# One Strassen phase for all products of the normalized input, attention behind it, the second FFN product last

### Which function is being tuned?

```python
xn  = layernorm(x)                                  # x: 16 x 2048 x 2048, per core 2 x 2048 x 2048
q   = xn @ Wq                                       # 2048 x 2048
kvl = xn @ Wkv                                      # 2048 x 512
k, v = kvl @ Wk, kvl @ Wv                           # 512 x 2048 each, 16 heads of 128
mask = (ki <= qi) & ((qi - ki < 128) | (ki < 16))   # window of 128 and 16 persistent keys
attn = softmax(where(mask, q k^T * 128**-0.5, min)) @ v
h   = gelu(xn @ w1 + b1)                            # w1: 2048 x 8192
g   = sigmoid(xn @ router_weight + router_bias)
y   = x + attn @ Wo + xn + g * (h @ w2 + b2)        # w2: 8192 x 2048
```

### What was edited?

- First phase: 168 positions. A position is a group of 256 columns of Wq (8 groups), Wkv (2) or w1 (32) times one token block of 1024 rows, as seven Strassen products of eight matmuls. The weight groups are loaded by GpSimd DMAs that cast f32 to bf16, VectorE makes the sums in SBUF, and the operands of w1 are not stored. For the first two token blocks nine groups are done one token block at a time; then each load serves two blocks, and everything is loaded a second time for blocks 2 and 3. Results go to DRAM (`q_d`, `kvl_d`, `h_d`), and so does `xn + x` (`xp_d`). In the same phase 32 casting loads of w2 are summed and stored as operands (`w2s`), and 24 tiles of Wk, Wv and Wo are cast.
- Second phase: attention, with only key, value and output products beside it. Its result plus `xp_d` goes to `part_d`.
- Third phase: the second FFN product in 16 groups, all by Strassen; the hidden values are loaded from `h_d`, the bias b2 enters as one-row matmuls in the first group of a token block, and GpSimd adds `part_d` to the sum.
- Mask and maximum stay two VectorE instructions, now one right behind the other; the normalization of the iteration before follows them instead of standing between them.

```diff
+class First:
+    def __init__(self):
+        self.visits = []
+        for tb in (0, 1):
+            self.visits += [(n, (tb,)) for n in range(9)]
+        self.visits += [(n, (0, 1)) for n in range(9, N_GRP)]
+        self.visits += [(n, (2, 3)) for n in range(N_GRP)]
...
+        self.ln_at = {t: t - FS for t in range(FS, 2 * FS)}
+        self.ln_at.update({t: 19 + 4 * (t - 2 * FS) for t in range(2 * FS, NT)})
...
+        self.w2_at = {20 + 4 * u: u for u in range(32)}
...
         if p + 1 < NB:
-            n = self.tiles([T_WKV + r for r in range(4)])
-            for j in range(4):
-                halves(("kvl", p + 1, j), "A", n)
...
-                    halves(("q", p + 1, g * 4 + j), "V", n)
...
+    def group_source(n, half):
+        if n < G_KV:
+            w, c = wq_d, n
+        elif n < G_H:
+            w, c = wkv_d, n - G_KV
         else:
+            w, c = w1_d, n - G_H
+        return w[half * 1024:(half + 1) * 1024,
+                 c * 256:(c + 1) * 256].rearrange("(c p) n -> p c n", p=128)
...
+        def ffn1(p):
+            v, n, tb = F.pos[p]
+            x, T, raw, sums = xr[tb % 2], xT[tb % 2], wraw[v % 2], wsum[v % 2]
...
+                if p == F.begin[v]:
+                    if m in (3, 4):
+                        e.wait_ge(l_w[v % 2], 32 * (v // 2 + 1))
+                    else:
+                        e.wait_ge(v_ws, 3 * v + {5: 1, 2: 1, 6: 2, 7: 2, 1: 3}[m])
...
+        for p in range(NPOS):
+            ffn1(p)
         for p, l in P.slots:
...
+        for G in range(NG):
+            for st in range(7):
+                ffn2(G, st)
...
+        def weight_sums(v):
+            x, out = wraw[v % 2], wsum[v % 2]
+            e.wait_ge(l_w[v % 2], 32 * (v // 2 + 1))
+            if v >= 2:
+                e.wait_ge(t_f1, f1_done(F.end[v - 2], 7))
+            e.tensor_tensor(out[:, 0:2].rearrange("q i c n -> q c i n"),
+                            x[:, 0].rearrange("q c (i n) -> q c i n", i=2),
+                            x[:, 1].rearrange("q c (i n) -> q c i n", i=2),
+                            ALU.add).then_inc(v_ws, 1)
...
             if p >= 0 and 0 <= it < N_IT:
-                mask(it)
+                mask_max(it)
             if p >= 0 and 0 <= it - 1 < N_IT:
                 normalize(it - 1)
-            if p >= 0 and 0 <= it < N_IT:
-                row_max(it)
...
+        def store_rows(fb, i, sl):
+            e.wait_ge(v_f2, f2_added(4 * fb + 3, 5 if i else 6, sl // 2 * 4 + 3))
...
+        def store_result(p):
+            v, n, tb = F.pos[p]
+            e.wait_ge(a_f1, f1_event(p, A11))
...
+            e.dma_start(out=dst, in_=hst[p % 2][:].rearrange("p i k t -> p (i k t)")
+                        ).then_inc(st_h[p % 2], 16)
...
+        def load_group(v):
+            if v >= 2:
+                e.wait_ge(v_ws, 3 * (v - 1))
+                e.wait_ge(t_f1, f1_done(F.end[v - 2], 4))
+            for half in range(2):
+                e.dma_start(out=wraw[v % 2][:, half], in_=group_source(F.visits[v][0], half)
+                            ).then_inc(l_w[v % 2], 16)
...
+        def add_base2(n):
...
+            e.wait_ge(l_base2[n % 3], 16 * (n // 3 + 1))
+            e.wait_ge(v_f2, f2_added(4 * fb + Q, F2_ORDER.index(m), k))
+            out = acc[:, 2 * D:2 * D + 2, u, j * 256:(j + 1) * 256]
+            e.tensor_tensor(out, out, base2[n % 3][:], ALU.add).then_inc(g_base, 1)
```

More of the change, by code:

```diff
@@ L122, in __init__, with tiles @@
         self.base += [(NB - 1, sl, pr) for pr in range(2) for sl in range(4)]
[L124 to L129, removed]
+    def tiles(self, p, ids):
         n = len(self.ring)
@@ L146, in unit @@
         return g
[L148 to L169, removed]
     def period(self, p):
         todo = []
[L174 to L180, removed]
         def out(m, subs):
             for sl in range(4):
-                n = self.tiles([T_WO + sl * 4 + r for r in range(4)])
+                n = self.tiles(p, [T_WO + sl * 4 + r for r in range(4)])
                 for s in subs:
-                    halves(("wo", m, sl, s), "V", n)
+                    g = self.unit(("wo", m, sl, s), "V", n)
+                    todo.append((g, 0, 2))
+                    todo.append((g, 1, 2))
                 self.ring_end[n:n + 4] = [len(self.units)] * 4
@@ L322, in build @@
     mvar = [A("mvar%d" % j, [128, 2], F32, 7968 + 32 * j) for j in range(2)]
[L324 to L334, removed]
@@ L427, in build, with x_rows, xp_rows @@
+    v_msk = sem("v_msk")
     t_pT, a_pT, t_av, a_av = sem("t_pT"), sem("a_pT"), sem("t_av"), sem("a_av")
+    l_ring2 = [sem("l_ring2_%d" % j) for j in range(RS)]
+    l_hT = [sem("l_hT%d" % j) for j in range(2)]
+    v_S, t_f2, v_f2 = sem("v_S"), sem("t_f2"), sem("v_f2")
+    l_base2 = [sem("l_base2_%d" % j) for j in range(3)]
+    g_base = sem("g_base")
+    st_y = [sem("st_y%d" % j) for j in range(8)]
+    def x_rows(t):
+        return x_d[t * 128 // S, t * 128 % S:t * 128 % S + 128, :]
+    def xp_rows(t):
+        return xp_d[t // FS, :, :, t % FS, :].rearrange("l p n -> p l n")
@@ new lines, in build, with f1_done, f1_event, f1_bank @@
+    NPOS = len(F.pos)
+    NV = len(F.visits)
+    def f1_done(p, m):
+        return 7 * p + F1_AT[m]
+    A5, A2, A12, A21, A22, A11 = range(1, 7)
+    V12, VY, V21, VU, V22, V11 = range(1, 7)
+    def f1_event(p, i):
+        return 6 * p + i
+    def f1_bank(p, m):
+        return ps_f[(F.slot[p] + F1_BANK[m]) % 8]
+    def tr_bank(t, hf):
+        return ps_f[(F.tr_slot[t] + hf) % 8]
+    def wait_slot_free(e, slot):
+        kind, *what = F.owner[slot]
+        if kind == "set":
+            e.wait_ge(a_set, what[0] + 1)
+        elif kind == "gate":
+            e.wait_ge(a_gate, what[0] + 1)
+        elif kind == "tr":
+            e.wait_ge(a_tr, what[0] + 1)
+        else:
+            p, j = what
+            if j == 3:
+                e.wait_ge(v_f1, f1_event(p, VY))
+            else:
+                e.wait_ge(a_f1, f1_event(p, (A11, A12, A22, None, A21)[j]))
@@ new lines, in wait_bank_left, with wait_results_stored, wait_rows_stored, wait_rows_loaded @@
+    def wait_bank_left(e, b):
+        n = len(F.owner)
+        wait_slot_free(e, max(i for i in range(n - 8, n) if i % 8 == b))
+    def wait_results_stored(e, p):
+        for j in range(2):
+            e.wait_ge(st_h[j], 16 * len(range(j, p + 1, 2)))
+    def wait_rows_stored(e, t):
+        b, use = F.x_buffer(t)
+        e.wait_ge(st_x[b], 16 * (use + 1))
+    def wait_rows_loaded(e, t):
+        b, use = F.x_buffer(t)
+        e.wait_ge(l_x[b], 16 * (use + 1))
+    def wait_all_base_stored(e):
+        for j in range(RB):
+            e.wait_ge(st_part[j], 16 * len(range(j, len(P.base), RB)))
@@ L634, in ffn1, with transposes @@
-        def ffn1(Q, n):
-            fb, g, pr = Q // 4 + 1, n // 2, n % 2
-            moving = {5: xnT2[:, 1, 1], 2: xnT2[:, 0, 0], 3: xnT2[:, 1, 0], 1: xT[1][:],
-                      4: xnT2[:, 0, 1], 6: xT[6][:], 7: xT[7][:]}
+            e.transpose(ps_f[1][:, 0:64], stg_f32[:], id_f32[0:64, 0:64]).then_inc(t_set, 1)
+            e.matmul(ps_f[2][:, 0:1], ones_row[:], rb_sb[:], start=True,
+                     stop=True).then_inc(t_set, 1)
+        def transposes(t):
+            e.wait_ge(a_xn, t + 1)
+            src = xn0[t % 3] if t < FS else xn
+            for hf in range(2):
+                a = F.tr_slot[t] + hf
+                if a >= 8:
+                    wait_slot_free(e, a - 8)
+                for c in range(8):
+                    i = e.transpose(as_h(tr_bank(t, hf))[:, c * 128:(c + 1) * 128],
+                                    src[:, 8 * hf + c, :], id_h[:])
+                i.then_inc(t_tr, 1)
@@ new lines, in ffn1 @@
+                if p == F.begin[v]:
+                    if m in (3, 4):
+                        e.wait_ge(l_w[v % 2], 32 * (v // 2 + 1))
+                    else:
+                        e.wait_ge(v_ws, 3 * v + {5: 1, 2: 1, 6: 2, 7: 2, 1: 3}[m])
+                for c in range(8):
+                    if m == 3:
+                        w = raw[:, 0, c, 0:128]
+                    elif m == 4:
+                        w = raw[:, 1, c, 128:256]
+                    else:
+                        w = sums[:, WS_ID[m], c, :]
+                    i = e.matmul(f1_bank(p, m)[:], w, moving[m][:, :, c, :],
+                                 start=(c == 0 and m not in (6, 7)), stop=(c == 7),
+                                 skip_group_check=m in (6, 7))
@@ L662, in ffn2 @@
+                i.then_inc(t_f1, 1)
+                t = F.ln_tile.get(p)
+                if t is not None and m == 3:
+                    transposes(t)
+                if t is not None and m == 6:
+                    gate(t)
+        def ffn2(G, st):
             m = F2_ORDER[st]
-            stationary = {4: hT[:, 1, 1], 3: hT[:, 0, 0]}
+            h = hT[G % 2]
+            stationary = {4: h[:, :, 1, 1, :], 3: h[:, :, 0, 0, :]}
```

(209 more changed lines are left out.)

1405 lines of the change are left out of this document (493 added, 912 removed).

### What did one profiled run look like?

The page is one execution under the profiler, slowest core; times in us unless marked ns, Lnnn a source line. Parts: engine busy times, 40 slices in busy tenths (PEclk is TensorE's granted clock), DMA queues, the critical chain, the costliest instruction groups (busy, mean ns, idle before and its releaser), DMA issues.

```text
span 4998.4 us, 79942 instructions; the slowest of 8 cores (4960.8 to 4998.4 us)
## 1 busy us (share of the span) xinstructions
PE 4764.0 (95%) x25431; PEld 2273.0 (45%) x25431; DVE 2689.7 (54%) x4985; ACT 1578.4 (32%) x3445; POOL 190.1 (4%) x291
## 2 busy tenths in 40 slices
PE   5989999989999998999998999998999999999998
PEld 2444444434444443444443444443455555455554
DVE  4755555446564564744645645545265555554554
ACT  4634343413102113021021320120254444444454
POOL 0000000000000000000000000000000000000001
PEclk9999999999999999999999999999999999999999
DMA  8999999996555568555567444446635645645646
GB/s 260 290 284 295 292 299 292 291 319 186 168 169 172 165 210 254 172 178 167 165 202 245 165 155 148 156 144 212 217 120 198 220 141 198 205 159 191 187 137 227
DMA packets 341921, 1031.11 MB, mean 206 GB/s; under 512 B 25552, under 2 KB 48656, under 8 KB 334352
## 3 DMA queue, kind: packets, MB, share of 16 engines
q1 hardware_dynamic: 281808, 830.93, 51.1%
q0 software_dynamic: 57600, 190.87, 13.4%
q10 hardware_dynamic: 2112, 4.19, 0.3%
HBM read 847.64 MB, written 224.40 MB: 214 GB/s over the span
## 4 chain that ended last, share of the span: by engine, by line
PE 78%; DMA 14%; DVE 3%; issue 2%; ACT 1%; SPq 0%; DVEq 0%; ACTq 0%; POOLq 0%; POOL 0%
PE ps L689 23%; PE ps L656 21%; PE ps L712 11%; DMA stage<-w 11%; PE ps L738 9%; PE ps L591 4%; PE ps L597 3%; DMA ringS<-w1s 2%; PE ps L728 2%; PE ps L721 2%; PE ps L781 2%; PE ps L803 1%; PE ps L760 1%; DMA ring<-wt 1%; DVE sums L888 1%
## 5 line engine op out<-in xcount | busy, mean ns | idle before, releaser
L689 PE MATMUL ps<-ringS,hS 128*128 128x512 bf16 x3840 | 832.7, 379 | 0.0
L656 PE MATMUL ps<-xnT,ringS 128*128 128x512 f16 x3072 | 700.1, 381 | 15.6 <-DMA ringS<-w1s 12.2
L712 PE MATMUL ps<-xnT,ring 128*128 128x512 f16 x2560 | 593.5, 381 | 13.4 <-DMA ring<-wt 13.2
L689 PEld LDWEIGHTS ps<-ringS,hS 128*128 128x128 bf16 x3840 | 375.0, 98 | 453.8
L656 PE MATMUL ps<-xT,ringS 128*128 128x512 f16 x2304 | 536.9, 383 | 29.9 <-DMA ringS<-w1s 29.9
L1059 DVE SCALAR_TENSOR_TENSOR acc<-ps,gcol,acc 128x512 f32<-128x512 f32 x576 | 424.7, 748 | 256.6 <-PE ps L689 256.6
L591 PE MATMUL ps<-xnT,raw 128*128 128x512 f16 x2048 | 462.0, 388 | 22.5 <-ACT raw L1228 11.3
L656 PEld LDWEIGHTS ps<-xnT,ringS 128*128 128x128 bf16 x3072 | 300.7, 98 | 385.3 <-issue 27.7
L1322 ACT ACTIVATE hT<-ps,b1T 128x512 bf16<-128x512 f32 x384 | 263.4, 686 | 663.9 <-DVE m2c L1010 329.0
L738 PE MATMUL ps<-ring,qT 128*128 128x512 bf16 x2048 | 472.6, 379 | 0.0
L597 PE MATMUL ps<-raw,hT 128*128 128x512 bf16 x2048 | 460.9, 387 | 11.5 <-DVE acc L921 11.5
(11 more groups left out here) (121 smaller groups left out, 4734.9 us busy)
## 6 DMA issues: line engine op xcount, KB each, us to landing
ring<-wt SPq DMA_DIRECT2D x368, 512.0 KB, 6.1
ringS<-w1s SPq DMA_DIRECT2D x336, 512.0 KB, 4.8
ringS<-w2s SPq DMA_DIRECT2D x336, 512.0 KB, 4.3
stage<-w SPq DMA_DIRECT2D x128, 1024.0 KB, 12.1
w1s<-sums SPq DMA_DIRECT2D x32, 1280.0 KB, 16.8
w2s<-sums SPq DMA_DIRECT2D x32, 1280.0 KB, 17.9
acc_d<-acc POOLq DMA_DIRECT2D x16, 2048.0 KB, 16.6
base<-acc_d POOLq DMA_DIRECT2D x64, 512.0 KB, 9.5
```

Source lines behind the costliest of these rows:

```text
L656: i = e.matmul(ps[:], w[:, c, pr * 128:(pr + 1) * 128], moving[m][:, :, c, :], start=(c == 0 and m not in (6, 7)), stop=(c == 7), skip_gro ...
L689: i = e.matmul(ps_f[k][:].rearrange("p (h n) -> p h n", h=2), a[:, c, s * 128:(s + 1) * 128], w[:, :, c % 4, :], start=(c == 0 and m not i ...
L712: i = e.matmul(ps[:], w[:, cc, j * 128:(j + 1) * 128], xnT[m % 2][:, half, :, idx, :], start=(c == 0), stop=(c == 15))
```

### How long did it take before?

| | us |
| --- | --- |
| median of 3 runs | 5024.06 |
| the runs | 5022.13 to 5029.61 |
| profiled execution, slowest core | 4998.4 |
| fastest core of it | 4960.8 |
| TensorE matmul busy | 4764.0 |
| VectorE busy | 2689.7 |
| ScalarE busy | 1578.4 |

### Did it help?

Change in run time: +2.2%.

The kernel became slower: 5130.46 and 5143.01 us, against 5025.41 us of the kernel before (five runs, 5022.13 to 5029.61), a ratio of 1.0219 (95% interval 1.0198 to 1.0239). The forecast was 4850 us.

A forecast was written before the change was run, and what follows sets the result against it. Matmuls on PE were taken to bound nearly everything, attention a vector chain. First phase (60 + 2041 + 50 + 40 us), attention (1000 + 60) and last stage (1569 + 15) gave 4835, with 26 us added about 4850; 8 in 10 between 4780 and 4950.

The forecast's parts named there:

- the matmuls that go: Whole kernel: 768 of 20480 matmuls fewer, at 0.217 us each, take away 167 us of pure PE work.
- the last stage: Second FFN product to the end: 7232 matmuls at 0.217 us make 1569 us, last stores 15 us.
- the order of mask, maximum and normalization: Attention: maximum right behind the mask takes the 0.282 us normalization off the chain, 1.95 us an iteration from 2.04.
- one ring: Attention's chain in the last period before: exponential, reciprocal, mask, normalization, maximum; the new order drops the 0.282 us normalization from it.
- the 1060 us of the sum: Attention: 512 iterations at 1.95 us, taken as 1000 us, with 60 us for fill and drain.
- the last period of the kernel before: Last attention period, six wide matmuls an iteration: 49 exponentials in 100 us, 2.04 us each, PE idle a tenth.
- the waits of the first phase: First 200 us and crowded stretches: waits on casting loads, x rows and stores, 40 us.
- its strongest way to the slower side: First phase: 512 B casting loads at half the rate make DMA the limit, about 5080 us; chance of slower 0.05.
- the step from span to time: Whole kernel: times were some 26 us above the span, so 4835 us becomes about 4850 to 4860.

### Why was the prediction wrong?

**The main cause.** Faster was forecast, 4850 us, and the kernel came out 2.2% slower (5130.46 and 5143.01 us against 5025.41, ratio 1.0219, interval 1.0198 to 1.0239), through two losses that experiments take away one by one. With the normalization put back between mask and maximum, attention took 1129 us in place of 1209 and the kernel 5059.27 us. With the casting weight loads writing pieces of 4 KB in place of 512 B, the first phase ended at 2258 us in place of 2349 and the kernel took 5047.95 and 5055.25 us. With both, 4964.45 to 4966.76 us, 1.2% faster than before (0.9859 to 0.9898). So these two alone turn the sign; neither has to do with how many matmuls are left. The wide pieces are a probe and no repair: they load the same bytes, but not the columns that the products need.

**Right in count, mis-sized in busy time: the matmuls that go.** 768 matmuls fewer were counted, at 0.217 us each, 167 us of work. The rate is right: the first phase ran at 800 us for 3708 matmuls, 0.216 us, where nothing held it up. But TensorE's busy time fell by 74 us only (4764.0 to 4689.9). In attention it is 987 us, where the time before less 2560 matmuls gives 909. The cause of that was not taken apart.

**Right: the last stage.** 1569 us of products and 15 us of final stores were forecast; it took 1583 us in all traces of the changed order. GpSimd's additions and the hidden values loaded again cost nothing that shows.

**Wrong: the order of mask, maximum and normalization.** The step was: the maximum right behind the mask takes the 0.282 us normalization off the chain, so an iteration falls from 2.04 to 1.95 us. It took 2.25 us. The prediction followed one ring (exponential, reciprocal, mask, maximum) and took the normalization for a bystander in it. But the normalization releases TensorE's transposes; behind these in TensorE's program stand wide matmuls, and for those VectorE's own evictions wait (59.8 us in 600 as changed, 48.5 with the old order). Delayed by a maximum of 0.44 us and a gap of 0.11 us, it made PE wait 89.4 us in 600 for the normalized block, against 53.2 with the old order, at 2.06 us an iteration. 0.19 us x 512 is 97 us; the stage gave back 80. The delay and the gap were not tried apart. In the kernel before, where the query and latent products keep TensorE 99% busy, the same reorder alone cost some 50 us (ratio 1.0097), part of it in a last stretch at a granted clock of 0.81 to 0.87.

Attention took 149 us more than the 1060 us of the sum. Beside the 80, the other 69 are these: 2.06 us an iteration in place of 1.95 is 56 us, as the order gave no gain, and filling and draining took 74 us (1129 less 512 x 2.06) where 60 were set down. The 2.04 us that the prediction read from the last period of the kernel before was a good price for the old order.

**Mis-sized: the waits of the first phase.** 40 us were set down for casting loads, row tiles and stores. From 60 us on, PE was idle 178 us of the phase: 46 up to 400 us, 97 from 400 to 1200 and 35 from 1200 to 1400. The phase ended 158 us later than forecast, and 91 us of that go with the piece size, which leaves 99 us idle (43, 24 and 33). The prediction saw the risk, named it as its strongest way to the slower side (5080 us) and gave that 5%; it should have been in the sum, since the change showed the 512 B pieces and the trace had no row for them. The stretch from 400 to 1200 us, where row tiles are loaded and stored beside the weights, has the DMA engines at 0.98; from 1400 to 2200 us, without row tiles, they stand at 0.77 and PE never waits. The queue with the casting loads took 1486 us of the engines with weight loads of 512 B pieces (1 KB read) and 1213 us with 4 KB ones (8 KB read), for the same bytes. By the Trainium skill's "DMA: Bandwidth & Descriptors", Specifications, 512 B is the smallest transfer for line rate. This case's trace does not bear that out for casting loads, and here the measurement decides. The other 67 us go mostly with the start and the change of blocks, which no run took away: at 1300 us, where blocks 2 and 3 come in, PE waited 13.6 us for their load and 12.4 us for their sums, and the granted clock from 1200 to 1400 us was 0.91.

**Why the gain stays small even with both losses gone: what the query and latent products had cost in attention.** Before, attention took 1513 us with 2560 such matmuls, 553 us of matrix time at 0.216 us each. Without them the best found was 1129 us, with the order put back, so taking them out shortened it by 384 us at the most (304 us as the change stood), while their 2240 Strassen substitutes cost 484 us in the first phase, where TensorE is full. They had run partly in time that the vector chain leaves to TensorE. The kernel before shows it in itself: with eleven wide matmuls an iteration took 2.86 us, with six in its last period 2.04, so that five matmuls of 1.08 us cost 0.82. So does the reverse: 384 matmuls (83 us) put into attention, the order put back and the pieces wide, cost 37 us there. The sum had priced attention by that last period, so this is no step that failed; it is the comparison that it never made. The Trainium skill's "Perfetto Trace Analysis", Optimization Strategy, says that a kernel whose bound changes from stage to stage may gain from interleaving them. This change undid such an interleaving, and the trace agrees, with PE idle 92 of 600 us in attention as changed.

**A small one: the step from span to time.** 26 us were added since the span of before was that far below its median. The span of the kernel after is 1.6 us below its own execution's time.

**Open.** What makes an iteration 2.06 us once the order is back. Leaving the mask out (0.44 us) gave 0.08 us, adding 0.16 us of matmuls cost 0.08 us. That the wide matmuls are dealt out unevenly, so that some iterations wait for TensorE and others for the vector chain, would fit both, but was not tried. Nor was a kernel that keeps the query and latent products in attention and changes the rest.

### What carries over to other kernels?

In a pipeline where two engines work in order, do not only ask which instruction is in the longest ring, ask whom each one releases: here the short normalization that frees TensorE's transposes had to go ahead of the longer maximum (2.06 us an iteration against 2.25). Matmuls that run beside a stage with a vector chain can be cheaper than their count; before they are moved or made fewer, compare what they cost there (here 304 to 384 us for 2560) with what they will cost in the new place (484 us for 2240). And give a new DMA shape its price by packets, not only by bytes.

### What did the runs show of the hardware?

Casting loads are dear by the piece. With the pieces of 186 weight loads (97.5 MB) widened from 512 B to 4 KB, their queue took 1213 us of all engines in place of 1486, while no byte more or less was moved; that is an estimated 26 ns of one engine for each of the 166,656 packets saved. The profile counts 512 KB for a load that reads 1 MB of f32, so a casting queue looks slower in GB/s than it is, and the share of busy engines is the safer row. And the maximum, when it stood right behind the mask whose result it waits for on a semaphore, started 0.11 us late (25.3 us in 235, and 19.2 in 176 with the reorder alone in the kernel before), a gap that an independent instruction between the two had filled.
